# Two-head attention: the shift of a score bank is split around the products and the next scores in another order

### What does this kernel compute?

```python
q = q * cos + rotate_half(q) * sin + fenc
k = k * cos + rotate_half(k) * sin + fenc
dots = jnp.einsum('bhid,bhjd->bhij', q, k) * scale
attn = jax.nn.softmax(dots, axis=-1)
out = jnp.einsum('bhij,bhjd->bhid', attn, v)
```

### Which lines change?

Of a unit's turned bank the shift of the head's own rows is now issued first and starts the accumulation, behind the waits for the maximum and for the free bank. The products follow at once and signal `products_ready`. Then come the scores of unit u+2, and last the shift of the other rows, which waits for `products_ready` and signals `turned_ready`. The number and shapes of the matmuls, and the order on DVE and ScalarE, are unchanged.

```diff
-        shift_begun = s.sem("shift_begun")
+        products_ready = s.sem("products_ready")
...
                 if own:
-                    pe.wait_ge(shift_begun, n + 1)
-                else:
                     if n == 0:
...
                     pe.wait_ge(max_ready, n + 1)
                     if not (g.first() and u < 2):
                         pe.wait_ge(pt_split, n - 1)
+                else:
+                    pe.wait_ge(products_ready, n + 1)
...
-                                     unit[rows, rows].unsqueeze(1).to_broadcast([half, TPB, half]), start=not own,
-                                     stop=False, skip_group_check=True)
+                                     unit[rows, rows].unsqueeze(1).to_broadcast([half, TPB, half]), start=own,
+                                     stop=not own, skip_group_check=True)
                 if not own:
-                    done.then_inc(shift_begun, 1)
+                    done.then_inc(turned_ready, 1)
...
-                                             of_q[rows, par, 0, q], start=False, stop=(i == 2 and j == TPB - 1),
-                                             skip_group_check=True)
-                done.then_inc(turned_ready, 1)
+                                             of_q[rows, par, 0, q], start=False, stop=False, skip_group_check=True)
+                done.then_inc(products_ready, 1)
...
                 if g.there():
-                    shift(g, u, False)
+                    shift(g, u, True)
+                    turned_products(g, u)
                 to = g if u < 2 else g.ahead(1)
                 if to.there():
                     score(to, (u + 2) % 4)
                 if g.there():
-                    shift(g, u, True)
-                    turned_score(g, u)
+                    shift(g, u, False)
```

More of the change, by code:

```diff
@@ L601, in shift, with turned_products @@
                     done = pe.matmul(turned[:, u % 2, h, :, rows], neg_max[rows, u, h:h + 1].to_broadcast([half, P]),
-                                     unit[rows, rows].unsqueeze(1).to_broadcast([half, TPB, half]), start=not own,
-                                     stop=False, skip_group_check=True)
+                                     unit[rows, rows].unsqueeze(1).to_broadcast([half, TPB, half]), start=own,
+                                     stop=not own, skip_group_check=True)
                 if not own:
-                    done.then_inc(shift_begun, 1)
-            def turned_score(g, u):
+                    done.then_inc(turned_ready, 1)
+            def turned_products(g, u):
                 par = g.par()
@@ L612, in turned_score @@
                 q = slice(u * P, (u + 1) * P)
-                for i, (of_k, of_q) in enumerate(((rot_hi, rot_hi), (rot_hi, rot_lo), (rot_lo, rot_hi))):
+                for of_k, of_q in ((rot_hi, rot_hi), (rot_hi, rot_lo), (rot_lo, rot_hi)):
                     for j in range(TPB):
```

### What does the profiler show before the change?

The page is one execution under the profiler, slowest core; times in us unless marked ns, Lnnn a source line. Parts: engine busy times, 40 slices in busy tenths (PEclk is TensorE's granted clock), DMA queues, the critical chain, the costliest instruction groups (busy, mean ns, idle before and its releaser), DMA issues. The chain is left out here.

```text
span 1213.6 us, 46999 instructions
## 1 busy us (share of the span) xinstructions
PE 1077.0 (89%) x19757; PEld 804.0 (66%) x19757; DVE 1031.2 (85%) x1690; ACT 932.7 (77%) x1283; POOL 799.6 (66%) x699
## 2 busy tenths in 40 slices
PE   1379999999999999999999999999967889989788
PEld 0256777777777777777777777777745756666567
DVE  5589999999999999999999999999858588888673
ACT  2579999989989899899898998989824466666454
POOL 3758988888888888888888888888324112212131
PEclk9889999999999999999999999999979899999989
DMA  6011211112112111111111211211000011111001
GB/s 234 18 36 41 49 39 46 46 38 52 40 41 52 37 48 44 39 49 42 46 46 38 50 42 40 53 37 46 12 3 4 24 37 46 30 32 49 4 18 53
DMA packets 38712, 51.63 MB, mean 43 GB/s; under 512 B 12326, under 2 KB 19656, under 8 KB 38248
## 3 DMA queue, kind: packets, MB, share of 16 engines
q1 hardware_dynamic: 35528, 44.70, 14.1%
q10 hardware_dynamic: 2976, 3.94, 1.0%
HBM read 6.64 MB, written 2.10 MB: 7 GB/s over the span
## 5 line engine op out<-in xcount | busy, mean ns | idle before, releaser
L927 DVE TENSOR_TENSOR ah_pt_lo<-ah_turned,ah_pt_hi 128x1024 f16<-128x1024 f32 x256 | 312.2, 1220 | 37.6 <-ACT ah_pt_hi L745 37.5
L920 DVE TENSOR_REDUCE ah_neg_max<-ah_scores 128x2 bf16<-128x1024 f32 x256 | 310.9, 1214 | 0.0
L738 ACT ACTIVATE ah_turned<-ah_turned 128x1024 f32<-128x1024 f32 x256 | 261.1, 1020 | 25.4 <-PE ah_turned L617 25.4
L745 ACT ACTIVATE ah_pt_hi<-ah_turned 128x1024 f16<-128x1024 f32 x256 | 262.2, 1024 | 8.2
L659 PE MATMUL ah_pv<-ah_v_hi,ah_pt_hi 128*128 128x65 f16 x2048 | 213.9, 195 | 1.2 <-DVE ah_heads_out L935 1.0
L660 PE MATMUL ah_pv<-ah_v_lo,ah_pt_hi 128*128 128x64 f16 x2048 | 212.0, 192 | 0.0
L661 PE MATMUL ah_pv<-ah_v_hi,ah_pt_lo 128*128 128x65 f16 x2048 | 210.9, 193 | 0.0
L659 PEld LDWEIGHTS ah_pv<-ah_v_hi,ah_pt_hi 128*128 128x128 f16 x2048 | 184.7, 97 | 21.7 <-issue 1.3
L528 POOL TENSOR_TENSOR ah_sin_part<-ah_sin_part,aw_sin 128x512 f32<-128x512 f32 x126 | 160.0, 1270 | 54.7 <-DMA ah_sin_part<-ah_qk_full 54.2
L660 PEld LDWEIGHTS ah_pv<-ah_v_lo,ah_pt_hi 128*128 128x128 f16 x2048 | 187.6, 98 | 0.7
L661 PEld LDWEIGHTS ah_pv<-ah_v_hi,ah_pt_lo 128*128 128x128 f16 x2048 | 187.7, 97 | 0.0
(11 more groups left out here) (251 smaller groups left out, 2487.3 us busy)
## 6 DMA issues: line engine op xcount, KB each, us to landing
ah_sin_part<-ah_qk_full SPq DMA_DIRECT2D x512, 64.0 KB, 2.1
b_k_stack<-b_k_hi SPq DMA_DIRECT2D x64, 32.0 KB, 1.9
out_x<-m_x_all SPq DMA_DIRECT2D x8, 256.0 KB, 2.0
m_x_all<-in_x ACTq DMA_DIRECT2D x1, 1792.0 KB, 9.0
b_q_stack<-b_q_hi ACTq DMA_DIRECT2D x56, 32.0 KB, 2.0
p_w_raw<-in_w_a SPq DMA_DIRECT2D x1, 1344.0 KB, 11.2
b_k_stack<-b_k_lo SPq DMA_DIRECT2D x32, 32.0 KB, 2.1
b_q_stack<-b_q_lo SPq DMA_DIRECT2D x32, 32.0 KB, 2.0
```

What stands on the lines that cost most here:

```text
L738: act.activation(turned[:, u % 2, :, :, :], turned[:, u % 2, :, :, :], ACT.Exp).then_inc(exp_ready, 1)
L745: act.activation(pt_hi[:, u, :, :, :], turned[:, u % 2, :, :, :], ACT.Copy).then_inc(pt_hi_ready, 1)
L920: dve.tensor_reduce(neg_max[:, u, :], scores[:], AX.X, ALU.max, negate=True).then_inc(max_ready, 1)
L927: dve.tensor_tensor(pt_lo[:, u, :, :, :], turned[:, u % 2, :, :, :], pt_hi[:, u, :, :, :], ALU.subtract).then_inc(pt_split, 1)
```

### How fast was the old version?

| | |
|---|---|
| median of 3 runs | 1213.72 us (1213.7 to 1215.79) |
| profiled execution | 1215.4 us, span 1213.6 us |
| PE / DVE / ACT / POOL busy share | 89% / 85% / 77% / 66% |
| one step, 300.00 to 312.70 us: PE / DVE / ACT busy | 12.27 / 11.77 / 11.44 us |
| 100 to 860 us: PE / DVE / ACT busy of 760 us | 733.07 / 704.69 / 685.56 us |
| granted clock of PE, 100 to 860 us | 1.00 |

### Faster or slower?

The kernel now needs 2.3% less time.

The changed kernel takes 1186.28 us (median of 4 runs, 1185.33 to 1186.87) against 1213.71 us for the kernel before: ratio 0.977, 95% interval 0.9753 to 0.9787. That is 27.4 us less; the profiled execution took 1186.87 us with a span of 1185.0 us. Of the four launches of the later kernel with the scores ahead of the products, one took 1520.57 us at a granted clock of 0.656 and is left out of that kernel's figures.

What follows compares the result with a forecast made beforehand. The prediction took a ring through DVE, PE and ScalarE, no engine alone, as the bound. Savings of 0.2 and 0.31 us less two 0.1 us charges net about 0.3 us; x 61 is 18, taken as 17: 1197 us, range 1187 to 1211.

Steps and rivals of the forecast that it cites:

- no single engine sets the step: First attention: one step takes about 12.7 us, set by DVE, PE and ScalarE releasing each other in turn.
- DVE's 0.55 us gap before the low half of unit 2: DVE idles 0.55 us once a step before unit 2's subtraction; claimed to fall to about 0.25 us.
- 0.2 us from unit 2 and 0.31 us from unit 1: Time saved because own shift and products fill the wait for the maximum, in unit 2 and the unit before it.
- The deduction of 0.1 us for each of the two last shifts: Charged against the gain because each last shift now waits for the products behind a short score.
- the sum: Savings in units 2 and 1 less the last shifts' cost: 0.3 us x 61 is 18 us, taken as 17.
- The 0.36 us at which ScalarE would bind: ScalarE's idle time before unit 2's exponential, taken as the limit; the net gain was claimed to be less.
- net gain of 0.3 us: Unit 2's exponential was to come about 0.3 us earlier each step, after the charge for the last shifts.
- the later scores would still be in time: Scores would end near 303.1 instead of 302.65, and DVE's maximum takes them at 303.80.
- the way to be slower: Unhindered scores come about 0.7 us later; slack missing by 0.2 us a step, no gain: 1226 us. Slower: chance 0.10.
- everything later in the ring moves with it: Maximum, addition and next projection were claimed to move earlier with DVE's shortened gap.
- the ring: DVE's maximum releases PE's scores, PE's turned bank releases ScalarE's exponential, its high half releases DVE's subtraction.
- two listed waits a step: Scores, and products behind them, wait for the running maximum: 38.8 us over 122 occurrences, two a step at 0.31 us.

### Why was the prediction wrong in size and right in mechanism?

The prediction said 17 us less, 1197 us. Measured are 27.4 us less, 1186.28 us.

**The measured cause.** A step of the first attention handles two heads in four units of 128 queries, and there are about 60 full steps. In the old order the turned products of a unit stood behind the next scores, and those waited for DVE's running maximum: 38.8 us over 122 waits between 100 and 860 us, now 1.1. With the products in front of the scores and the second shift part behind them, the exponential of unit 2, on which DVE's next low half hangs, starts 0.49 us earlier in the step, and the step falls from 12.74 to 12.28 us. 0.46 us over some 60 steps is the measured 27.4 us. With the new order in unit 2 alone the kernel took 0.9894 of the time before, in units 1 and 2 0.9848, in units 1, 2 and 3 0.9766, and in all four 0.977.

**That no single engine sets the step, and that DVE's 0.55 us gap before the low half of unit 2 is where the gain arrives: right.** With unit 2 alone changed PE's weight loads waited more for the maximum (49.2 against 36.6 us between 100 and 830 us) and the kernel still gained 12.9 us, while DVE's gap fell to 0.35 us. The whole change took the gap to 0.11 us, where 0.25 was predicted.

**0.2 us from unit 2 and 0.31 us from unit 1, before deductions: right.** Measured are 0.21 and 0.28 us: from the first shift load of unit 2 to its exponential PE needed 1.56 us before and 1.35 after, and unit 2 begins 5.34 instead of 5.62 us behind DVE's product with cos q.

**The deduction of 0.1 us for each of the two last shifts: this step failed.** It was the term of the sum that was mis-sized, and it should have been zero. The last shift does wait 0.18 us for the products, but the old order had the same kind of wait in the same span: its own-rows shift waited for the first shift part, 0.23 us in unit 0, which nothing else held up. Unit 0, which waited for no maximum, took PE 1.95 us from its first shift load to the next projection in both orders. These are its weight loads before:

```profile
308.92 0.10 PEld L601 LDWEIGHTS ah_turned<-ah_unit,ah_neg_max 64*128 64x128 bf16 x2 [0.42 <-issue]
...
309.27 0.10 PEld L601 LDWEIGHTS ah_turned<-ah_unit,ah_neg_max 64*128 64x128 bf16 x2 [0.23 <-PE ah_turned L601]
...
310.87 0.10 PEld L144 LDWEIGHTS ah_side<-aw_xt_hi,aw_w_hi 128*128 128x128 f16 x1
```

and after:

```profile
300.43 0.10 PEld L601 LDWEIGHTS ah_turned<-ah_unit,ah_neg_max 64*128 64x128 bf16 x2 [0.42 <-issue]
...
301.45 0.10 PEld L601 LDWEIGHTS ah_turned<-ah_unit,ah_neg_max 64*128 64x128 bf16 x2 [0.18 <-PE ah_turned L617]
...
302.38 0.10 PEld L144 LDWEIGHTS ah_side<-aw_xt_hi,aw_w_hi 128*128 128x128 f16 x1
```

Without the deduction the sum is 0.51 us, and 0.49 came; with unit 2 alone 0.22 us a step were measured where the deduction leaves 0.1.

**The 0.36 us at which ScalarE would bind: too low as well.** The prediction took ScalarE's idle time before the exponential of unit 2 for all that it could give. But queued activations of ScalarE that do not depend on each other overlap. After the copy of v (0.59 us long) the exponential now starts 307.23 - 306.75 = 0.48 us later; before, with an idle time of 0.36 us, it started 303.47 - 302.52 = 0.95 us later. These are the two rows of before, in ScalarE's timeline:

```profile
302.52 0.59 ACT L766 ACTIVATE ah_v_full<-ah_side 128x512 f32<-128x512 f32 x1
303.47 1.01 ACT L738 ACTIVATE ah_turned<-ah_turned 128x1024 f32<-128x1024 f32 x1 [0.36 <-PE ah_turned L617]
```

So an idle time of 0.36 us hid 0.95 - 0.48 = 0.47 us. The Trainium skill (ScalarE: Activation LUTs, section "What ACT_TABLE_LOAD costs") has back-to-back activations overlap by about 93 ns; this trace shows 0.59 - 0.48 = 0.11 us. The wrong limit did no harm to the forecast only because the net gain of 0.3 us, mis-sized itself, stayed below it.

In the changed kernel this limit is reached: the exponential took up the 0.47 us in full. ScalarE runs with no listed idle time from the copy behind PE's projection to the high half of unit 2:

```profile
301.31 0.60 ACT L752 ACTIVATE ah_qk_full<-ah_side 128x512 f32<-128x512 f32 x1 [0.78 <-PE ah_side L146]
...
308.29 1.02 ACT L744 ACTIVATE ah_pt_hi<-ah_turned 128x1024 f16<-128x1024 f32 x1
```

PE's turned bank is ready at the same moment: the exponential starts 307.23 - 306.90 = 0.33 us behind the load of the last shift, as it does (310.88 - 310.55) with unit 2 alone changed, where ScalarE still idled for it. So a faster PE alone would not bring this exponential forward; that is read from the rows, and no run tried it.

**That the later scores would still be in time: right, and the way to be slower did not come.** In unit 0 the scores are loaded 0.74 us behind the first shift load, where it was 0.02 us. DVE's idle time before all 256 maxima together is 0.0 us before and 0.1 us after.

**That everything later in the ring moves with it: true of the whole change, but without a reason given, and so by luck.** The sum has terms for units 1 and 2 only. Of the two listed waits a step one is unit 3's, and the sum left it out. With units 1 and 2 changed and unit 3 not, the exponential of unit 2 was fully early and the kernel gained only 18.5 us: the products of unit 3 stood behind a 0.79 us wait for the maximum, and the output projection and the values behind them came too late for DVE's division. With unit 3 changed as well the step lost the last 0.15 us.

**Which part of the change pays.** In the full step neither part alone pays much. With the shift parts exchanged but the scores still ahead of the products the kernel was 1.7% slower (ratio 1.0171), since the last shift then waits 0.23 us with nothing to cover it. With the products ahead of the scores but the whole shift in front it gained 0.5% (ratio 0.9952), since the shift parts wait for each other and each unit costs PE 0.21 us more than in the change. The scores between the two shift parts save that time. In the first four steps, which have no output projection, the products ahead of the scores with the whole shift in front were enough: 11.63 us a step against 12.07 before and 11.62 in the change.

### What carries over to other kernels?

When in-order work that waits for another engine stands ahead of work that does not, exchange them; a step like this one, which no engine fills, gains what the chain loses, not what the busiest engine saves. Before a new wait is charged, look whether the old order had one in the same span. When an idle time is taken for what can be gained, add the overlap that back-to-back instructions of that engine show, and follow the shortened chain once around the ring: the next unit in the old order can hold back a third of the gain.

### What did the runs show of the hardware?

Where PE waits on a semaphore of its own between two groups of matmuls that write the same bank, the price depends on what lies between them. With the scores in between, PE's unit took 1.95 us whichever group came first, though the weight load still idled 0.18 to 0.23 us. With nothing in between it took 2.16 us (both shift parts first) or 2.17 us (scores ahead of the products): 0.21 to 0.22 us more.

Matmuls of the two row halves with no semaphore between them run two at a time. Eight products, four in each half, start every 0.22 to 0.23 us, 0.028 us each; matmuls of the whole array with the same 128 columns start every 0.05 to 0.06 us. The Trainium skill (TensorE: Matmul & The Clock Gate, section "The mechanism") says that tiles of the array in different row groups overlap, and these rows agree:

```profile
305.51 0.22 PE L145 MATMUL ah_side<-aw_w_lo,aw_xt_hi 128*128 128x128 f16 x1
305.56 0.22 PE L146 MATMUL ah_side<-aw_w_hi,aw_xt_lo 128*128 128x128 f16 x1
...
306.00 0.39 PE L617 MATMUL ah_turned<-ah_rot_hi 64*128 64x128 f16 x8
306.23 0.39 PE L617 MATMUL ah_turned<-ah_rot_lo,ah_rot_hi 64*128 64x128 f16 x8
```

The granted clock of PE was 1.00 in the steady stretch of both kernels, so none of the difference there is the clock's.
